# Self-attention of a decoder block: two heads' features per projection matmul, halves doubled by transfers, maxima turned in one matmul

### What does this kernel compute?

```python
xq = einsum('bsh,oh->bso', x, wq)            # x normalised; 128 -> 16*64 features
xk, xv = ...                                 # the same with wk, wv
xq = xq.reshape(bsz, 16, 512, 64)            # without a transpose: one "head" is
xk, xv = ...                                 # 32 tokens x 16 chunks of 64 features
scores = softmax(einsum('bhid,bhjd->bhij', xq, xk) * 64 ** -0.5)
out = einsum('bhij,bhjd->bhid', scores, xv).reshape(bsz, 512, 1024)
x = x + einsum('bso,ho->bsh', out, wo)
```

### What was edited?

A projection job now makes two chunks (128 features, 64 on each half of the partitions) with the same six matmuls; there are 8 jobs in a part, every second step from 4 to 18, where there were 16. The copies and subtractions of a job are made for each half by itself: two copies on ScalarE, four subtractions on VectorE, which come one step later. The second copy of the high queries, and the high keys in `keys_ones`, are now written by transfers that SyncE issues, two of 64 KB for the queries and two for the keys of each group, between `qk_ready` and the scores. The scores run 9 steps ahead instead of 11. The maxima of a group stand in columns 0, 32, 64 and 96 of a zeroed 128 x 128 tile, one matmul turns them, and four copies of 128 elements put the rows in place, where four matmuls and one copy of 512 elements did.

```diff
-LAG_ST, LAG_SM = 3, 11
+LAG_ST, LAG_SM = 3, 9
-JOBS = {1: ("xt", 0), 2: ("wo", 0), **{s: ("qk", s - 3) for s in range(3, 19)},
-        19: ("v", 0), 22: ("v", 1), 26: ("v", 2), 31: ("v", 3)}
+PAIRS = C // 2
+JOBS = {1: ("xt", 0), 2: ("wo", 0), **{4 + 2 * i: ("qk", i) for i in range(PAIRS)},
+        20: ("v", 0), 24: ("v", 1), 28: ("v", 2), 31: ("v", 3)}
...
+            def keys_down(g):
+                sp.wait_ge(qk_ready, (g // HG + 1) * PAIRS)
+                if g >= 2:
+                    sp.wait_ge(p_ready, (g - 1) * KB)
+                if g >= 1:
+                    sp.wait_ge(keys_ones_ready, g * 32)
+                for h, own in enumerate(halves):
+                    sp.dma_start(keys_ones[lower, g % 2, h * HALF:(h + 1) * HALF].bitcast(F32), flat_half(g, 1, h, own))\
+                      .then_inc(keys_ones_ready, 16)
+            def double_queries(g):
+                sp.wait_ge(qk_ready, (g // HG + 1) * PAIRS)
+                if g >= 1:
+                    sp.wait_ge(q_doubled, g * 32)
+                for h, own in enumerate(halves):
+                    sp.dma_start(flat_half(g, 0, h, halves[1 - h]), flat_half(g, 0, h, own)).then_inc(q_doubled, 16)
+            sp.wait_ge(ones_ready, 5)
+            for g in range(4):
+                double_queries(g)
+            for g in range(PARTS * HG):
+                keys_down(g)
+                ahead = g - g % HG + 2 * ((g + 2) % HG) + (HG if g % HG >= HG - 2 else 0)
+                if (g + 2) % HG < HG // 2:
+                    for q in (ahead, ahead + 1):
+                        if 4 <= q < PARTS * HG:
+                            double_queries(q)
             sp.wait_ge(job_full, jobs_before(PARTS - 1))
...
-                    act.activation(qk[slot][:, :, :, i, :], bank.rearrange("p (w g t) -> p w g t", w=2, g=HG),
-                                   ACT.Copy).then_inc(hi_ready, 1)
+                    made = bank.rearrange("p (w g t) -> p w g t", w=2, g=HG)
+                    for h, own in enumerate(halves):
+                        last = act.activation(qk[slot][own, :, :, h * PAIRS + i, :], made[own], ACT.Copy)
+                    last.then_inc(hi_ready, 1)
...
-                row = q_lo[slot if gl < HG else 1 - slot][0:1, gl % HG].rearrange("p c t -> p (c t)")
-                act.activation(row, ov[0:1, (gl + 1) % 2, :], ACT.Copy).then_inc(max_rows_ready, 1)
-            def high_keys(g, gl, own_part, slot):
-                s = slot if gl < HG else 1 - slot
-                act.wait_ge(hi_ready, (own_part + 1) * C)
-                act.activation(keys_ones[DH:P, gl % 2, :], qk[s][0:DH, 1, gl % HG].rearrange("p c t -> p (c t)"),
-                               ACT.Copy).then_inc(keys_ones_ready, 1)
+                row = q_lo[slot if gl < HG else 1 - slot][DH:DH + 1, gl % HG].rearrange("p c t -> p (c t)")
+                for b in range(KB):
+                    last = act.activation(row[:, b * P:(b + 1) * P], ov[GT * b:GT * b + 1, (gl + 1) % 2, 0:P], ACT.Copy)
+                last.then_inc(max_rows_ready, 1)
...
-                    dve.tensor_tensor(q_lo[slot][DH:P, :, i, :], half[DH:P, 0], qk[slot][DH:P, 0, :, i, :].bitcast(F32),
-                                      ALU.subtract)
-                    k_lo = qk[slot][DH:P, 1, :, i, :]
-                    dve.tensor_tensor(k_lo, half[DH:P, 1], k_lo.bitcast(F32), ALU.subtract).then_inc(qk_ready, 1)
+                    for h, own in enumerate(halves):
+                        at = h * PAIRS + i
+                        q_hi, k_hi = (qk[slot][own, w, :, at, :].bitcast(F32) for w in range(2))
+                        dve.tensor_tensor(q_lo[slot][lower, :, at, :], half[own, 0], q_hi, ALU.subtract)
+                        last = dve.tensor_tensor(qk[slot][halves[1 - h], 1, :, at, :], half[own, 1], k_hi, ALU.subtract)
+                    last.then_inc(qk_ready, 1)
...
-                    if k in jobs and jobs[k][0] != "v":
+                    if k in jobs and jobs[k][0] in ("xt", "wo"):
                         rest(jobs[k], 1 - slot, part)
+                    if k - 1 in jobs and jobs[k - 1][0] == "qk":
+                        rest(jobs[k - 1], 1 - slot, part)
...
                 wait_for(pe, max_ready, m - 1)
+                if b == 0:
+                    pe.wait_ge(q_doubled, (m + KB) * (32 // KB))
...
-                for b in range(KB):
-                    last = pe.matmul(ov[0:DH, (gl + 1) % 2, b * P:(b + 1) * P],
-                                     neg_max[:, gl % 4, b:b + 1].broadcast_to([P, DH]), ident_r[:], start=True, stop=True)
-                last.then_inc(max_turned, 1)
+                pe.matmul(ov[:, (gl + 1) % 2, 0:P], neg_max[:, gl % 4, :], ident_r[:], start=True, stop=True).then_inc(max_turned, 1)
```

More of the change, by code:

```diff
@@ L119, in statistics @@
     inverse_roots(dve, chain, moments, rstd, work, root_wanted, root_ready)
-JOBS = {1: ("xt", 0), 2: ("wo", 0), **{s: ("qk", s - 3) for s in range(3, 19)},
-        19: ("v", 0), 22: ("v", 1), 26: ("v", 2), 31: ("v", 3)}
+PAIRS = C // 2
+JOBS = {1: ("xt", 0), 2: ("wo", 0), **{4 + 2 * i: ("qk", i) for i in range(PAIRS)},
+        20: ("v", 0), 24: ("v", 1), 28: ("v", 2), 31: ("v", 3)}
 ORDER = list(JOBS.values())
 FIRST_JOBS = [j for j in ORDER if j[0] != "wo"]
-WEIGHT_PIECES = [(w, slice(c, c + C // 4)) for c in range(0, C, C // 4) for w in range(2)]
+WEIGHT_PIECES = [(w, slice(c, c + PAIRS // 2)) for c in range(0, PAIRS, PAIRS // 2) for w in range(2)]
 START = [("s", 0), ("s", 1), ("s", 2), ("s", 3), ("v", 0), ("turn", 0), ("s", 4), ("v", 1), ("s", 5), ("st", 0),
-         ("s", 6), ("st", 1), ("v", 2), ("s", 7), ("s", 8), ("v", 3), ("st", 2), ("s", 9), ("turn", 1), ("s", 10)]
+         ("s", 6), ("st", 1), ("v", 2), ("s", 7), ("s", 8), ("v", 3), ("st", 2), ("turn", 1)]
 def jobs_of(has_before, has_next):
@@ L179, in self_attention @@
     attn = sb("attn", [P, C // 2, PT], F32)
-    neg_max = sb("neg_max", [P, 4, KB], F32R)
+    neg_max = sb("neg_max", [P, 4, P], F32R)
     turned, inv_sum = sb("turned", [P, HALF], F32), sb("inv_sum", [P, HALF // 32], F32)
@@ L186, in self_attention @@
     ident = t["ident"]
-    w_raw = attn[:].rearrange("p a b -> p (a b)").rearrange("p (w c d) -> p w c d", w=2, c=C)
+    w_raw = attn[:].rearrange("p a b -> p (a b)").rearrange("p (w c d) -> p w c d", w=2, c=PAIRS)
+    lower, upper = slice(0, DH), slice(DH, P)
+    halves = (lower, upper)
     sc = psum("scores", [P, 2, POS], F32)
@@ L205, in self_attention @@
     max_turned, max_rows_ready = sem("max_turned"), sem("max_rows_ready")
-    keys_ones_ready = sem("keys_ones_ready")
+    keys_ones_ready, q_doubled = sem("keys_ones_ready"), sem("q_doubled")
     st_full, p_ready = sem("st_full"), sem("p_ready")
@@ L218, in freed @@
         if kind == "qk":
-            return qk_ready, (part + 1) * C + i + 1
+            return qk_ready, (part + 1) * PAIRS + i + 1
         if kind == "v":
@@ L229, in bank_of @@
         return pj[:, ORDER.index(job) % 2, :]
-    def twice(a):
-        return a.rearrange("p c (o d) -> p c o d", o=1).broadcast_to([P, C // 4, 2, DH])
     def weights_low(eng, pieces):
@@ L238, in weights_low @@
             eng.wait_ge(w_hi_ready, n + 1)
-            eng.tensor_tensor(w_lo[:, w, cs], twice(w_raw[:, w, cs]), w_hi[:, w, cs].bitcast(F32), ALU.subtract)\
+            eng.tensor_tensor(w_lo[:, w, cs], w_raw[:, w, cs], w_hi[:, w, cs].bitcast(F32), ALU.subtract)\
                .then_inc(w_ready if n < 2 else w_rest_ready, 1)
@@ L259, in _, with flat_half @@
             sp.dma_start(woT[:], t["woT_in"]).then_inc(wv_loaded, 16)
+            def flat_half(g, w, h, rows):
+                return qk[g // HG % 2][rows, w, g % HG, h * PAIRS:(h + 1) * PAIRS, :].rearrange("p c t -> p (c t)").bitcast(F32)
+            def keys_down(g):
[23 more added lines that the diff above has]
+                            double_queries(q)
             sp.wait_ge(job_full, jobs_before(PARTS - 1))
@@ L271, in _ @@
             pool.memset(ones[:], 1.0).then_inc(ones_ready, 1)
+            pool.memset(neg_max[:].bitcast(F32), 0.0).then_inc(ones_ready, 1)
             def whole_tokens(target):
@@ L310, in _ @@
             for w, cs in WEIGHT_PIECES:
-                act.activation(w_hi[:, w, cs], twice(w_raw[:, w, cs]), ACT.Copy).then_inc(w_hi_ready, 1)
+                act.activation(w_hi[:, w, cs], w_raw[:, w, cs], ACT.Copy).then_inc(w_hi_ready, 1)
             def evacuate(job, slot, part):
@@ L339, in steps @@
                         exponentials(part * STEPS + ahead, ahead, part * HG + ahead // KB)
-                    if k % KB == 1 and (has_next or k + 2 * KB < STEPS):
-                        ahead = k // KB + 2
-                        high_keys(part * HG + ahead, ahead, part + ahead // HG, slot)
                     if k in jobs and jobs[k][0] != "wo":
@@ L368, in _ @@
             act.activation(ident_r[:], ident[:], ACT.Copy).then_inc(ident_ready, 1)
-            act.wait_ge(ones_ready, 4)
-            for g in range(2):
```

(40 more changed lines are left out.)

### What did one profiled run look like?

How to read it: one execution, slowest core, us unless ns; L and a number is a source line. 1 busy time by engine, 2 the same in 40 slices (tenths; PEclk the granted TensorE clock), 3 DMA queues, 4 the chain that set the end, 5 groups by cost and what they waited for, 6 DMA issues and landing times. The chain is left out here.

```text
span 923.3 us, 16502 instructions
## 1 busy us (share of the span) xinstructions
PE 862.1 (93%) x5460; PEld 620.1 (67%) x5460; DVE 599.8 (65%) x1388; ACT 447.0 (48%) x803; POOL 365.5 (40%) x303
## 2 busy tenths in 40 slices
PE   3999999999899999899999998699999479999998
PEld 3676676676576676576676665567666368888887
DVE  4777677587477677567677585745886575555554
ACT  3765565465355555456555564335455452323222
POOL 7154444444344444444444465527676240000000
PEclk9999999999899999899999999569999669999999
DMA  4000000000000000000000100900000000000000
GB/s 140 1 2 1 2 1 1 2 1 1 3 2 1 2 1 1 3 2 1 2 1 1 41 1 13 252 1 1 1 0 1 1 0 1 12 0 11 0 11 11
DMA packets 17719, 12.17 MB, mean 13 GB/s; under 512 B 9440, under 2 KB 16864, under 8 KB 17520
## 3 DMA queue, kind: packets, MB, share of 16 engines
q1 hardware_dynamic: 17648, 11.24, 4.3%
HBM read 10.19 MB, written 1.05 MB: 12 GB/s over the span
## 5 line engine op out<-in xcount | busy, mean ns | idle before, releaser
L289 POOL TENSOR_TENSOR p_sum<-p_sum,probs 128x512 f32<-128x512 f32 x128 | 163.4, 1276 | 167.1 <-ACT probs L330 164.7
L402 DVE TENSOR_REDUCE neg_max<-scores 128x1 fp32r<-128x512 f32 x256 | 175.2, 686 | 68.9 <-PE scores L537 65.8
L330 ACT ACTIVATE probs<-scoresT 128x512 f32<-128x512 f32 x256 | 150.5, 589 | 55.0 <-PE scoresT L582 49.5
L558 PE MATMUL out_and_sum<-probs,vals_self 128*64 128x256 f32 x1024 | 140.3, 396 | 0.0
L286 POOL TENSOR_TENSOR p_sum<-probs 128x512 f32<-128x512 f32 x64 | 81.9, 1280 | 128.8 <-ACT probs L330 128.8
L319 ACT ACTIVATE qk<-projected 128x512 fp32r<-128x512 f32 x120 | 71.0, 592 | 98.9 <-PE projected L513 98.1
L578 PE MATMUL scoresT<-qk 128*128 128x512 f32 x256 | 110.9, 433 | 6.1 <-issue 6.1
L558 PEld LDWEIGHTS out_and_sum<-probs,vals_self 128*64 128x64 f32 x1024 | 62.8, 137 | 65.2 <-issue 34.6
L582 PE MATMUL scoresT<-q_lo,keys_ones 128*128 128x512 f32 x256 | 103.8, 405 | 0.7
L537 PE MATMUL scores<-qk 128*128 128x512 f32 x256 | 102.1, 400 | 2.1 <-DVE qk L417 1.5
L1213 ACT ACTIVATE gate<-g 128x512 f32<-128x512 f32 x72 | 42.9, 597 | 118.1 <-PE u L1334 118.0
(11 more groups left out here) (204 smaller groups left out, 1603.2 us busy)
## 6 DMA issues: line engine op xcount, KB each, us to landing
ctx_rep<-in_ctxT SPq DMA_DIRECT2D x4, 616.0 KB, 7.7
up<-in_up SPq DMA_DIRECT2D x2, 1024.0 KB, 6.8
x_res<-in_x SPq DMA_DIRECT2D x4, 256.0 KB, 3.5
down<-in_down SPq DMA_DIRECT2D x1, 1024.0 KB, 8.9
out<-x_res SPq DMA_DIRECT2D x4, 256.0 KB, 2.3
attn<-in_wqT SPq DMA_DIRECT2D x1, 512.0 KB, 4.9
attn<-in_wkT SPq DMA_DIRECT2D x1, 512.0 KB, 6.9
wvT<-in_wvT SPq DMA_DIRECT2D x1, 512.0 KB, 7.0
```

The costliest lines, as they stand in the source:

```text
L289: pool.tensor_tensor(total, total, probs[:, ml % PB, :], ALU.add)\
L330: act.activation(probs[:, ml % PB, :], st[:, ml % 2, :], ACT.Exp, scale=DH ** -0.5).then_inc(p_ready, 1)
L402: dve.tensor_reduce(neg_max[:, ml // KB % 4, ml % KB:ml % KB + 1], sc[:, ml % 2, :], AX.X, ALU.max, negate=True).then_inc(max_ready, 1)
L558: pe.matmul(ov[DH * odd:DH * odd + DH, gl % 2, 0:HALF], vals[:, gl, b, :], probs[:, (gl * KB + b) % PB, HALF * odd:HALF * odd + HALF], sta ...
```

### What were the times without the change?

| | before |
|---|---|
| median of 3 runs | 918.53 us (918.06 to 919.76) |
| the profiled execution | 925.08 us |
| its span in the trace | 923.3 us |
| TensorE matmul busy, whole span | 862.1 us (93%) |
| VectorE busy, whole span | 599.8 us (65%) |
| ScalarE busy, whole span | 447.0 us (48%) |
| from 117 to 234 us of the span: TensorE / VectorE / ScalarE / GpSimd busy | 116.83 / 84.40 / 67.61 / 54.89 us of 117 |
| granted TensorE clock in that stretch | 1.00 |

### What was expected?

TensorE was taken to set the self-attention's pace, with VectorE becoming the limit in groups with jobs after the change. Gains of 31 and 7 us less 8 us of losses gave 30 us, about 889 us; 876 to 907 in 8 of 10 cases.

### Faster or slower?

Change in run time: -3.6%.

| | before | after |
|---|---|---|
| median | 919.14 us (4 runs) | 886.09 us (4 runs, 884.69 to 888.41) |
| the profiled execution | 925.08 us | 888.41 us |
| its span | 923.3 us | 886.6 us |
| TensorE busy | 862.1 us | 811.4 us |
| VectorE busy | 599.8 us | 597.5 us |

The ratio is 0.9636, with a 95% interval of 0.9598 to 0.9673: 33.1 us faster. The two profiled executions differ by more, 36.7 us, because that of before lies 5.9 us above its median.

The account below looks back on a forecast made before the run.

Parts of the forecast that it names:

- TensorE's halved projection work: Groups with projection jobs: two jobs instead of four, at 0.76 us of TensorE each, save 1.52 us a group.
- The step that failed: Groups with jobs: VectorE becomes the limit at about 7.6 us; 1.1 us gained in each, 31 us in all.
- VectorE comes close behind: Self-attention: VectorE follows TensorE closely, occupied 7.45 us of an 8.72 us group, and the change leaves that work unchanged.
- One matmul for the maxima: Turn of the maxima: one matmul instead of four saves about 0.2 us a group, 7 us over some 35 other groups.
- The row copies: Path from maxima to transposed scores: four short copies take perhaps 1.1 us against 0.58 us, costing 3 us in the last part.
- The transfer ahead of the first scores: Prologue: the same VectorE work is followed by a transfer before the first scores, costing about 3 us.
- SyncE was to reach the next layer's loads later: Loads for the next layer: SyncE gets to them later, costing 2 us.
- The strongest way to the other side: Most of 64 groups: transfers queue on SyncE, keys or queries come 1 us late, TensorE's clock drops; near 930 us.

### Why the prediction came near, and which step failed

The forecast was 889 us, 30 us of gain; measured were 886.09 us and 33.1 us. The main cause of the gain is TensorE's halved projection work: with the projection's matmuls issued twice, and nothing else touched, a group of four steps with two jobs went from 7.17 us, measured on TensorE from one turn of the maxima to the next, back to 8.61 us (8.72 us before, with four jobs), and the whole kernel to 929.83 us.

- The step that failed: VectorE was to become the limit in groups with jobs, so that a group comes to about 7.6 us and gains only 1.1 us of the 1.7 us removed. VectorE got no relief (597.5 us busy for 599.8 us) and has no wait in such a group, but it did not set the pace. With one of each job's four subtractions left out, some 0.85 us less of VectorE's work a group, TensorE's group stayed at 7.17 us and the kernel at 884.74 us, not to be told from 886.09 us. TensorE's work moved the group each time: two jobs' worth of matmuls more (0.72 us each) made it 8.61 us, the old turn (0.13 us more) made it 7.30 us, and a third of the projection's matmuls less (0.46 us) made most groups 6.78 us and the kernel 876.72 us. So TensorE, whose need the sum put at 7.0 us, set the pace at 7.17 us, and a group with jobs gained 1.55 us, nearly all that was removed; with 1.1 us for each of 28 groups the sum was 12 us too low.
- VectorE comes close behind, as the prediction says. Its operations take 7.22 us a group, not the 7.45 us that the sum took from the kernel before, and in the run without a third of the projection's matmuls it held the fourth group of a part-step at 6.95 us. That it does not hold TensorE up in the changed kernel hangs on a move that the sum had no term for, the subtractions one step later: with them put back in their job's step both engines' groups took about 7.55 us and the kernel 896.02 us, so the move is worth 8 to 10 us.
- One matmul for the maxima was to give 0.2 us in each other group, 7 us: this didn't come. The four other groups of a part-step take 32.6 us before and 32.5 us after. With the old turn (four matmuls, one row copy) put back they took 32.5 us as well, since with the new turn TensorE waits for the four row copies once in most parts, about 0.8 us, which the sum left out. The old turn cost 0.13 us in each group with jobs and won 2.1 us in the last part: 887.26 us, not to be told from the changed kernel.
- The row copies were to cost 3 us in the last part: right in size, that part is 2.55 us longer, and 2.1 us of it went with the old turn put back. The four copies take 1.10 us where the one took 0.59 us, as estimated. The Trainium skill ("ScalarE: Activation LUTs", What ACT_TABLE_LOAD costs) gives an activation with immediate scale and bias 186 ns and 0.833 ns an element, by which 128 and 512 elements would take 293 and 613 ns; the traces are near it, with 267 and 577 ns.
- The transfer ahead of the first scores was to cost 3 us: right. The scores start 2.8 us behind the last subtraction, where it was 0.05 us. The subtractions end 0.8 us earlier than before, so the first scores come 1.9 us later and the first reciprocal 3.2 us later. The Trainium skill ("DMA: Bandwidth & Descriptors", Anatomy of one DMA) puts the fixed part of a transfer that GpSimd issues at about 2.0 us; no run here issues these that way, and the 64 KB transfers, issued by SyncE, land in 2.0 us.
- SyncE was to reach the next layer's loads later, at 2 us: not seen, and no row stands behind the 2 us. From the last reciprocal to the end both spans take 354.1 us.
- The strongest way to the other side, transfers that come late in most groups, didn't happen. Of the waits of TensorE in the self-attention one, of 8.4 us in the prologue, is for queries, and one, of 1.6 us, for keys. TensorE's short waits for the row copies, 0.2 us in most groups of the last part, left its granted clock at 1.00 from 498 to 530 us.

By the trace the terms are 42.4 us for the part-steps, less 3.2 us and 2.55 us: 36.7 us. That is 3.6 us more than the medians say, since the profiled execution of before lies 5.9 us above its median and that of after 2.3 us. The sum had 12 us too little for the groups with jobs, 7 us too much for the others and 2 us too much for the losses. That it came within 3 us of the measured time is in part luck, since its two largest errors go opposite ways.

### What carries over to other kernels?

An engine without a recorded wait is not by that the one that sets the pace. In the changed kernel neither TensorE (7.17 us a group) nor VectorE (7.22 us) waits in a group with jobs; the runs that took work from one engine at a time told them apart: 0.85 us less of VectorE's work gave nothing, 0.46 us less of TensorE's gave 0.4 us. Distances between one engine's instructions show that engine's own pace, so a group is best cut on both. Moving the dependent work one step later kept VectorE out of TensorE's way: it was worth 8 to 10 us here, and nothing in the kernel before. Splitting one small copy into four nearly doubles its time on the path (1.10 us for 0.59 us) and shows only where nothing else covers it.

### What was not expected of the hardware?

Two of the seven part-steps are about 5 us longer than the others, before and after. Both lie where the kernel's loop over pairs of parts begins its next pass. In the second of them TensorE pauses for 2.97 us in the changed kernel's trace, with no wait that the profile shows, and then its granted clock is 0.50, the 1.2 GHz level, from 357 to 363 us: matmuls of 512 columns start 0.43 us apart, as against 0.23 us otherwise.

```profile
357.64 0.79 PE L604 MATMUL scoresT<-qk 128*128 128x512 f32 x1 [2.97 <-issue]
358.23 0.63 PE L608 MATMUL scoresT<-q_lo,keys_ones 128*128 128x512 f32 x1
358.66 0.63 PE L566 MATMUL scores<-qk 128*128 128x512 f32 x1
```
```profile
357.00:363.00 6.00, 5.36 (x17) 3.16 (x18) 3.26 (x8) 2.26 (x6) 1.27 (x1) 0.50 0.11 27
```

With the pause and the slow stretch behind it this part-step takes 65.8 us instead of 61.2 us. What TensorE does in the pause isn't shown. The short waits of the last part do not bring the clock down, but they are longer than they are recorded: the row says 0.22 us, while the starts of the two matmuls lie 0.61 us apart instead of 0.24 us, since the recorded duration of a matmul covers part of the pause behind it.

The stretch from the last reciprocal to the end, which none of the runs' edits touch, took 354.1 us in the traces of before and after and 348.6 to 354.2 us in the other six. From 30 to 45 us behind the last reciprocal the granted clock was 0.50 in the three traces of 354 us, and 0.75 to 0.79 in the five shorter ones. Part of what two executions of one kernel differ by can lie there.
